# A decoder's last feed-forward network: two stages with barriers rewritten as one pipeline of 32 units

### Which function is being tuned?

```python
scores = jax.nn.sigmoid(xf.astype(jnp.float32) @ gate.T)
sfc = scores + corr_bias
...
sel = jax.lax.top_k(sfc, TOPK)[1]
top_scores = jnp.take_along_axis(scores, sel, axis=1)
...
lat = xf @ fc1_w.T
xs = lat[tok]
...
    he = relu2(xs @ w1[e].T) @ w2[e].T
...
routed = comb @ fc2_w.T * SCALE
shared = relu2(xf @ up_w.T) @ down_w.T
return (routed + shared).reshape(Bv, Sv, D)
```

### Which lines change?

Only `latent_experts` and its helpers change. On every engine the instructions ahead of it stand as before.

- The loop, its barriers and `finish` go. The stage is one list `units` of 32: four groups of 512 tokens, each with four shared and four routed units, in the order of `PHASES`.
- The layer norm goes group by group. Transposes (`turn`) and gate matmuls (`gate`) stand between the shared units at the steps in `TURN_AT` and `GATE_AT`. The choice of experts still takes all tokens at once (`route`), and no routed unit precedes it.
- `fc1` is multiplied into `w1` and `fc2` into `w2` at the start (`fold_weights`): the latent projections go, and a routed unit starts from `xT` as a shared one does.
- The gates are cut into three bfloat16 parts (`cut_gates`), turned by bfloat16 matmuls (`turn_gates`), and spread by a bfloat16 matmul with `pick`, 24 rows deep.
- `second` makes `hm` the operand that is loaded and the weights the one that streams: four matmuls of 128 columns in place of one of 512, and the result stands as tokens by features, so `YT` and its transposes go. Shared and routed units of a group add up in one bank.
- POOL squares the shared units. DVE keeps the routed ones (`weigh`).
- Each group's part of `X` is written out as soon as it is done.

```diff
+    PHASES = ((SHARED, 0), (SHARED, 1), (SHARED, 2), (ROUTED, 0), (SHARED, 3), (ROUTED, 1), (ROUTED, 2), (ROUTED, 3))
+    units = [(kind, g, k) for kind, g in PHASES for k in range(NE)]
...
+    TURN_AT = {1: 1, 3: 2, 5: 3}
+    GATE_AT = {2: 0, 4: 1, 6: 2, 7: 3}
+    SIGMOID_AT = 9
+    MASK_AT = {nth(SHARED, 2, NE - 1): 0, nth(ROUTED, 0, 1): 1, nth(ROUTED, 1, 1): 2, nth(ROUTED, 2, 1): 3}
...
+                for g in range(NQ):
+                    sp.wait_ge(s["x_done"], g + 1)
+                    sp.dma_start(rows[:, group(g), :], core.X[:, group(g), :]).then_inc(s["out_done"], 16)
...
+                        pool.wait_ge(s["h_raw"], n + 1)
...
+                        g.tensor_tensor(hm[:, n % HR, :], hs[:, n % HR, :], hs[:, n % HR, :], ALU.mult)\
+                            .then_inc(s["hm_shared"], 1)
...
+                def first(n):
...
+                        mm(PS[:, spread_bank(spread_at("pick", n)), :], pick[0:PARTS * E, k * P:(k + 1) * P],
+                           wT[0:PARTS * E, cols(g)], start=True, stop=True, **free).then_inc(s["g_psum"], 1)
...
+                    wide = w("L3f_up") if kind == SHARED else w1f
+                    mm(PS[:, Z_BANK + n % ZR, :], wide[:, k * P:(k + 1) * P], xT[:, cols(g)], start=True, stop=True, **free)\
+                        .then_inc(s["z_psum"], 1)
...
+                    for t in range(QT):
+                        ins = mm(PS[:, O_BANK + g % OR, t * P:(t + 1) * P], hm[:, n % HR, t * P:(t + 1) * P], back[:, k * P:(k + 1) * P],
+                                 start=(kind == SHARED and k == 0 and t == 0), stop=(kind == ROUTED and k == NE - 1), **free)
...
+                fold_weights()
+                turn(0)
+                for n in range(N + LAG):
+                    if n < N:
+                        first(n)
+                    if n in TURN_AT:
+                        turn(TURN_AT[n])
+                    if n >= LAG:
+                        second(n - LAG)
+                    if n in GATE_AT:
+                        gate(GATE_AT[n])
+                    if n in MASK_AT:
+                        turn_gates(MASK_AT[n])
...
+                    if n == SIGMOID_AT:
+                        act.wait_ge(s["gexp_in"], 1)
+                        a(sg[:, :, :], sf[:, :, :], ACT.Exp, scale=-1.0).then_inc(s["gexp_out"], 1)
...
+                def cut_gates():
+                    hi, mid, lo = (wparts[:, :, k, :] for k in range(PARTS))
+                    step(v.tensor_copy(hi, wt[:, :, :]))
+                    step(v.tensor_tensor(wrest[:, :, :], wt[:, :, :], hi, ALU.subtract))
+                    step(v.tensor_copy(mid, wrest[:, :, :]))
+                    v.tensor_tensor(lo, wrest[:, :, :], mid, ALU.subtract).then_inc(s["gate_mask"], 1)
...
+                stats(0)
+                stats(1)
+                for g in range(NQ):
+                    apply(g)
+                    if g + 2 < NQ:
+                        stats(g + 2)
+                route()
+                cut_gates()
```

### What did one profiled run look like?

How to read it: one execution, slowest core, us unless ns; L and a number is a source line. 1 busy time by engine, 2 the same in 40 slices (tenths; PEclk the granted TensorE clock), 3 DMA queues, 4 the chain that set the end, 5 groups by cost and what they waited for, 6 DMA issues and landing times. The chain is left out here.

```text
span 1607.0 us, 30377 instructions
## 1 busy us (share of the span) xinstructions
PE 1193.3 (74%) x9009; PEld 776.2 (48%) x9009; DVE 999.6 (62%) x4165; ACT 641.5 (40%) x1541; POOL 580.5 (36%) x1112
## 2 busy tenths in 40 slices
PE   3799899994283589999983758846577649994886
PEld 2455555552283355555542746636555424542332
DVE  5677787764764677887725653556567548754232
ACT  2356554442032055666650324302254226662221
POOL 3544488883332344454303334224301123210000
PEclk8799999997596699999995878767877759996898
DMA  5444755510021434554300231002200043310000
GB/s 181 124 132 135 221 175 180 173 46 16 29 61 56 142 112 131 155 180 153 116 4 29 60 114 66 14 24 61 68 6 1 25 137 107 119 33 1 0 0 26
DMA packets 139966, 137.07 MB, mean 85 GB/s; under 512 B 12240, under 2 KB 109136, under 8 KB 139680
## 3 DMA queue, kind: packets, MB, share of 16 engines
q1 hardware_dynamic: 131200, 110.62, 22.6%
q0 software_dynamic: 8608, 24.55, 4.7%
HBM read 83.32 MB, written 49.18 MB: 82 GB/s over the span
## 5 line engine op out<-in xcount | busy, mean ns | idle before, releaser
L839 ACT ACTIVATE L0a_Pr<-PS 128x512 f32<-128x512 f32 (+1 forms) x256 | 136.9, 547 | 136.5 <-PE PS L741 87.6
L839 ACT ACTIVATE L1a_Pr<-PS 128x512 f32<-128x512 f32 (+1 forms) x256 | 136.0, 547 | 99.5 <-PE PS L741 50.5
L556 POOL TENSOR_TENSOR L0a_PG<-L0a_Pr,L0a_G 128x512 f32<-128x512 f32 x80 | 105.8, 1327 | 24.8 <-issue 11.6
L962 DVE CUSTOM_DVE_ANT_0 L1a_junk<-PS,L1a_neg 128x256 bf16<-128x256 f32 x256 | 94.7, 419 | 29.4 <-PE PS L714 29.1
L714 PE MATMUL PS<-L0a_Kst,Qm 128*128 128x256 bf16 (+1 forms) x512 | 94.7, 272 | 17.0 <-DVE L0a_mx L962 9.9
L714 PE MATMUL PS<-L1a_Kst,Qm 128*128 128x256 bf16 (+1 forms) x512 | 93.6, 269 | 17.1 <-DVE L1a_mx L962 9.7
L962 DVE CUSTOM_DVE_ANT_0 L0a_junk<-PS,causal_q 128x128 bf16<-128x128 f32 (+1 forms) x256 | 78.5, 352 | 36.7 <-PE PS L714 36.0
L962 DVE CUSTOM_DVE_ANT_0 L1a_junk<-PS,causal_q 128x128 bf16<-128x128 f32 (+1 forms) x256 | 78.3, 352 | 36.2 <-PE PS L714 35.6
L736 PE MATMUL PS<-Qm,L0a_Kst 128*128 128x512 bf16 (+1 forms) x256 | 91.2, 356 | 9.9 <-DMA Qm<-L0a_mT 7.1
L965 DVE TENSOR_REDUCE L3x_mx<-PS 128x2 f32<-128x512 f32 x128 | 83.8, 685 | 23.0 <-PE PS L714 22.7
L736 PE MATMUL PS<-Qm,L1a_Kst 128*128 128x512 bf16 (+1 forms) x256 | 90.5, 354 | 7.3 <-DMA Qm<-L1a_mT 4.1
(11 more groups left out here) (735 smaller groups left out, 3186.8 us busy)
## 6 DMA issues: line engine op xcount, KB each, us to landing
Qm<-q_image SPq DMA_DIRECT2D x160, 128.0 KB
sorted_in<-zeros POOLq DMA_DIRECT2D x16, 516.0 KB, 4.3
L0a_Kst<-k_image SPq DMA_DIRECT2D x64, 128.0 KB
ffn_w_<-L_ffn POOLq DMA_DIRECT2D x32, 256.0 KB, 3.5
L1a_Kst<-k_image SPq DMA_DIRECT2D x64, 128.0 KB
ffn_w_<-L_ffn SPq DMA_DIRECT2D x16, 256.0 KB, 6.7
L3x_Kst<-k_image SPq DMA_DIRECT2D x32, 128.0 KB
k_image<-L0a_kpart SPq DMA_DIRECT2D x16, 192.0 KB, 2.4
```

Source lines behind the costliest of these rows:

```text
L556: g.tensor_tensor(PG[:, V_ % GATED_RING, :].rearrange("p (h q) -> p h q", h=2), Pr[:, V_ % RING, :].rearrange("p (h q) -> p h q", h=2), G[ ...
L839: a(Pr[:, V_ % RING, 0:2 * nq], PS[:, T_BANK + v % 2, 0:2 * nq], ACT.Exp, scale=SCALE)\
L962: ins = v.tensor_tensor_reduce(junk[:, tt, par, 0:nk], scored[:, par], off, 1.0, LOWEST, ALU.add, ALU.max, mx[:, i % 2, tt, par, hp:hp + 1])
```

### How long did it take before?

| What | Value |
|---|---|
| Median of 3 runs | 1614.1 us (1609.74 to 1616.28) |
| The profiled execution's own time | 1609.21 us |
| Its span, on which the rows below are counted | 1607.0 us |
| Busy share of the span | PE 74%, DVE 62%, ACT 40%, POOL 36% |
| Mean granted clock of TensorE | 0.855 of full speed |

### What did the forecast say?

TensorE was taken to set the pace while units run. Six steps summed to 91.8 us for the stage in place of 144.0, 52.2 less: 1557.0 us profiled, 1562.0 as a median, range 1550 to 1580.

### What happened to the run time?

Run time went down by 3.0%.

| | Before | After |
|---|---|---|
| Median, first comparison (4 runs each) | 1615.19 us | 1563.15 us, ratio 0.970 (0.966 to 0.974) |
| Median, second comparison (11 and 6 runs) | 1610.2 us | 1564.15 us, ratio 0.971 (0.969 to 0.973) |
| The profiled execution's own time | 1609.21 us | 1562.94 us |
| Its span | 1607.0 us | 1561.1 us |

The change is faster: by 52.0 us in the first comparison, by 46.1 in the second, by 46.3 between the two profiled executions. The forecast was 1562.0 us. Its sum is better judged inside the stage, because the work ahead of the stage, the same in every kernel here, doesn't take the same time twice: over twelve profiles the stage's first VectorE instruction lies anywhere from 1459.92 to 1467.73 us (in before at 1463.04, in after at 1465.03). That instruction is zero here, as in the prediction.

What follows compares the result with a forecast made beforehand.

Steps and rivals of the forecast that it cites:

- To the first unit: Step 1, from the stage's first instruction through the first layer norm, transposes and copy to `xT`: 6.3 us.
- To the last gate matmul: Step 2, units 0 to 7 with turns and gate matmuls on TensorE, one cold start included: 19.4 us.
- The choice: Step 3, DVE's choice of experts: 12.0 us free plus 3.4 held up by POOL's squares, 15.4; TensorE stands for 8.4.
- the rival without a hold-up: In the choice, POOL and DVE pass each other: 3.4 us less, 1558.6 us; chance 0.20.
- The gates reach the first routed unit: Step 4, after the choice: four bfloat16 matmuls 0.5, cast of 24 rows 0.69, semaphores 0.1: 1.3 us.
- The rest: Step 5, from the first spread to the last addition, routed units 1.97 us apart: 46.0 us.
- The cold start: In step 5, TensorE's slow clock after standing idle: 2.0 us.
- The bank waits: In step 5, short waits where a spread needs its bank back, at four places: 1.0 us.
- Out: Step 6, writing out the last group's 256 KB, 2.6 us, to the span's end: 3.4 us.
- the loads of `second`: Rival: four float32 loads per unit aren't hidden, a `second` takes 3.7 us: 1644 us, slower; chance 0.03.
- the clock is 1.00: Rival it answers: TensorE stays at 1.2 GHz all through the stage: 1613 us, no change; chance 0.05.
- DVE does not pace the routed units: Rival it answers: DVE's multiplications at 1487 ns make a routed unit 2.97 us: 1578 us; chance 0.08.

Runs made afterwards that it cites:

- two groups ahead: Against the kernel after, only two shared groups stand ahead of the first routed one, sigmoid one unit earlier: 1563.29 us (1 run).
- the kernel on ACT: Against the kernel after, ACT squares the shared units and POOL none: 1555.66 us (1 run).
- all three edits: Against the kernel after: spread padded to 128 rows, fourth shared group ahead of the first routed one, shared squares on ACT: 1547.57 us (6 runs).

### Why was the prediction right, step by step?

The forecast held, 1562.0 for a measured 1563.15, and its mechanism stands; one term of the sum was mis-sized by 4.8 us. That the median came out so close is luck. The sum was for a profiled execution, 1557.0, and that took 1562.94: 4.3 more in the stage, and 2.0 more ahead of it, which the sum took as unchanged. The medians of the first comparison lie 52.0 apart, where the stage lost 47.9; in the second they lie 46.1 apart.

1. *To the first unit:* 6.3 planned, 6.6 measured.
2. *To the last gate matmul:* 19.4 planned, 19.7 measured.
3. *The choice:* 15.4 planned, 14.2 measured. On a free DVE it takes 10.6 (two groups ahead); the sigmoid behind a ReLU adds 1.1 (a wait of 1.50 for 0.38), which makes 11.7 for my 12.0. The hold-up was 2.5, not 3.4: a square took 1.04 us, and I had used the 1.27 of L556, a multiplication of two different operands; four times the 0.23 between them are the 0.9. That four squares would be met was right (of the twelve ahead of the first routed unit only these four ran beside the choice), and the rival without a hold-up (1558.6) fell with the kernel on ACT. The rule of the Trainium skill, page "SBUF — State Buffer", section "Who interferes with whom", that the prediction cites agrees with the rows of L2515, L2522 and L2503, which read two operands in SBUF: each ends just behind a square, and none is held when POOL is idle. L2513 was held as well and reads one, which that sentence doesn't cover. TensorE stood for 7.2 instead of 8.4.
4. *The gates reach the first routed unit:* 1.3 planned, 1.5 measured.
5. *The rest:* 46.0 planned, 51.4 measured. This is the step that failed in size: the sign set for it, units 1.97 apart and 46 us, did not come. The spread was priced at 0.21 from L736, whose operand fills all 128 rows; a spread of 24 rows costs 0.51 with what it does to the `first` behind it, 16 x 0.30 = 4.8 more. The kernel with 128 rows shows the planned 1.97 and about the planned 46 us for this step. That its X, too, is the planned 88.4 is luck: its choice starts 1.0 later than planned and takes 1.2 less. The cold start was 2.0 planned; the first routed unit and a half took 4.29 + 2.11 where a warm one takes 2.27 + 1.38, so 2.75. The bank waits, 1.0 planned, are the 0.9 in three pieces of 0.3 (L2408 for `ht`).
6. *Out:* 3.4 planned, 2.7 measured; the four transfers landed after a median of 2.3 us, where 2.6 was planned. SP issues the last transfer at the addition's end, in its queue's timeline of after, where the earlier trace rows had the whole output:

```profile
1558.45 0.37 SPq L2342 DMA_DIRECT2D out<-X  x1
```

The differences, +0.3 +0.3 -1.2 +0.2 +5.4 -0.7, make the 4.3 us by which 96.1 exceeds 91.8. Of the other rivals, the loads of `second` are hidden as L1251 said (0.89 for eight instructions), the clock is 1.00 from 1513.30 on, and DVE does not pace the routed units: none of its 32 multiplications takes more than 0.693 us, and the limit was 0.98.

### What carries over to other kernels?

Take a price from a row of the same shape in every dimension, the depth of the operand too: filling a narrow matmul up to 128 rows with zeros cost nothing on the path here and gave back 0.30 us for each unit in a steady stream. When cheap work is put beside a chain of short instructions as cover, count what it does to that chain; here 7.0 us of cover with its squares on POOL gave back 2.5 to 3.5, while with the squares on ACT the choice took 12.35 with three shared groups ahead and with four. A hole of 2.7 us or more in TensorE's stream was paid twice here, once for itself and once for the half clock behind it; with all three edits TensorE waits 0.9 us for the gates' cast, and the clock stays at 1.00.

### What did the runs show of the hardware?

- A spread of 24 or 64 rows between matmuls of 128 rows costs 0.30 us more than one of 128 rows in bfloat16 (2.27 and 2.27 against 1.97 per unit), a float32 one of 24 rows 0.39 more (3.00 against 2.61). The time of the load itself doesn't change, 0.09 and 0.10. The Trainium skill, page "TensorE: Matmul & The Clock Gate", section "LDWEIGHTS (loading the stationary operand)", says that a load of few rows takes as long as one of 128, and the rows agree; what the depth changes here is whether the load lies beside the matmul before it.
- The price of a cold start doesn't grow with the wait here. After 2.7, 7.2 and 10.7 us without work the first routed unit took the same 0.58 + 2.00 + 1.71, and after 5.3 us 0.02 less. The start of the second, 1.38 or 1.39 when warm, took 2.49 after 2.7 us, 1.39 after 5.3, 1.90 and 2.11 after 7.2 (two executions), and 2.13 after 10.7. Together that is 3.1, 2.0, 2.5, 2.75 and 2.8 us lost.
- A DVE instruction held up beside POOL is held for what is left of POOL's instruction: one of 0.29 took 1.10, and one of 0.18 on 128x16 elements took 0.66. Not every instruction is held: a `RECIPROCAL` of 0.95 and a `TENSOR_REDUCE` of 0.35 took the same beside a square and without.
